# Sampling in a deformable-convolution kernel: two TensorE passes per convolution, step results in two PSUM banks

### Which function is being tuned?

```python
y0f = jnp.floor(sy); x0f = jnp.floor(sx)
dy = sy - y0f; dx = sx - x0f
val = gather(y0, x0, (1 - dy) * (1 - dx)) + gather(y0, x0 + 1, (1 - dy) * dx) \
    + gather(y0 + 1, x0, dy * (1 - dx)) + gather(y0 + 1, x0 + 1, dy * dx)
patches = val.reshape(Bx, C, KK, Hx, Wx)
out = jnp.einsum('bikhw,oik->bohw', patches, weight.reshape(Cout, Cin, KK))
...
f_w = deform_conv2d(xr, off_w, w_dcnw, b_dcnw)
f_h = deform_conv2d(xr, off_h, w_dcnh, b_dcnh)
```

### What was edited?

Each convolution is done in two passes: four samples with five blocks, then six samples with eight blocks. Samples are made ten ahead of the step in place of six. The nine taps of a sample are laid in two PSUM banks in place of three: for five rows, five taps in each bank, the tenth place kept at zero, so that VectorE multiplies 900 elements in place of 810; for six rows 4.5 taps in each, where tap 4 is sampled as two matmuls of three rows. The transposes' results and the sums take two banks each. A pair of hats is released after the first tap of the next sample, the last pair of a pass at the first convolution matmul, in place of at the first convolution matmul each time. The additions of the row weights are two a tile in place of four, and the loads and stores of the running sums move later in a tile.

```diff
-    RP, AHEAD, LEAD = 8, 12, 6
+    RP, AHEAD, LEAD = 8, 12, 10
     EXTRA = AHEAD // 2 + 1
     LEN = TAPS * CG
-    NPR = NG // 2
-    pieces = [range(2 * LEN * g // 128, 2 * LEN * (g + 1) // 128) for g in range(NPR - 1)]
-    pieces.append(range(2 * LEN * (NPR - 1) // 128, NCK))
+    passes = [(0, 4, range(5)), (4, 6, range(5, NCK))]
...
-        VA = p.sb([128, 2, NG * LEN])
-        VT = p.sb([128, 2, 3, 128])
+        VA = p.sb([128, 2, NCK * 128])
+        VT = p.sb([128, 8, 128])
         ACC = p.sb([128, 3, 2, CM])
         FT = p.sb([HM, 2, 4, 128])
         QX = p.sb([W, 1])
-        PT = [p.ps([128, 3, 512]) for _ in range(2)]
-        PR = p.ps([128, 512])
-        PF = p.ps([128, 512])
+        PT = [p.ps([128, 2, 512]) for _ in range(2)]
+        PR = p.ps([128, 2, 512])
+        PF = p.ps([128, 2, 512])
...
+        def spread(nr):
+            if nr == 5:
+                return [(t, 0, 5, t // 5, t % 5 * 5) for t in range(TAPS)]
+            return [(t, 0, 6, 0, 6 * t) for t in range(4)] + [(4, 0, 3, 0, 24), (4, 3, 3, 1, 0)] + \
+                [(t, 0, 6, 1, 6 * t - 27) for t in range(5, TAPS)]
...
-                        sum_load(i, 2 + b * NT + y)
                         for q in range(10):
                             pair_load((10 * i + q) % RP, b, y, q)
                             if q == 0 and i % 3 == 0:
                                 chunk_load(i, b, e.snap(near * (4 * (y // 3) + PADT - 6) + w * STEP + 3))
-                            if q == 3:
+                            if q == 4:
+                                sum_load(i, 2 + b * NT + y)
+                            if q == 9:
                                 done = b * NT + y if i >= 2 else e.snap(((w + 31) >> 5) * NRB + (b * NT + y))
                                 store_tile(i, done, s_st[i % 2])
...
-                def sample(m):
+                def sample(m, freed=0):
                     i, j, g = m // NB % NRB, m % NB, m % NG
                     if j == 0 and i % 3 == 0:
                         e.wait_ge(s_xw[i // 3 % 2], 16).then_inc(s_xw[i // 3 % 2], -16)
                     e.wait_ge(s_hx, 1).then_inc(s_hx, -1)
                     nr = depth(m)
-                    for t in range(TAPS):
+                    for t, r, count, bank, at in spread(nr):
                         for h in range(2):
-                            o, first = 64 * h, BASES[i % 3][h] + t // 3
-                            ins = e.matmul(PT[j % 2][o:o + 64, t // 3, t % 3 * nr * CG:(t % 3 + 1) * nr * CG],
+                            o, first = 64 * h, BASES[i % 3][h] + t // 3 + r
+                            ins = e.matmul(PT[j % 2][o:o + 64, bank, at * CG:(at + count) * CG],
                                            HX[:, m // 2 % RP, m % 2, t * 128 + o:t * 128 + o + 64],
-                                           XW[:, i // 3 % 2, first:first + nr, g * CG:(g + 1) * CG],
+                                           XW[:, i // 3 % 2, first:first + count, g * CG:(g + 1) * CG],
                                            start=True, stop=True, tile_position=(0, o))
+                            if t == 0 and h == 1 and freed:
+                                ins.then_inc(s_free, 1)
                     ins.then_inc(s_t, 1)
 
-                def turn_sum(i, conv):
+                def turn_sum(i, conv, bank=1):
 
                     for h in range(2):
-                        ins = e.transpose(PR[0:HM, (2 + h) * 128:(3 + h) * 128], ACC[:, i % 3, conv, h * HM:(h + 1) * HM],
-                                          k.ident[:, :])
+                        ins = e.transpose(PR[0:HM, bank, (2 + h) * 128:(3 + h) * 128],
+                                          ACC[:, i % 3, conv, h * HM:(h + 1) * HM], k.ident[:, :])
                     return ins
 
+                e.wait_ge(s_ps, 2).then_inc(s_ps, -2)
                 for m in range(2):
                     sample(m)
                 for m in range(2, LEAD):
                     e.wait_ge(s_pt, 1).then_inc(s_pt, -1)
-                    if m % 2:
-                        e.sem_inc(s_free, 1)
-                    sample(m)
+                    sample(m, m % 2 == 0)
+                e.wait_ge(s_pt, 2)
+                e.sem_inc(s_free, 1)
                 e.wait_ge(s_w, 16).then_inc(s_w, -16)
 
                 def body(b, y2, w):
-                    for n in range(0, NBB, 2):
-                        conv, g = n // NG % 2, n % NG // 2
-                        e.wait_ge(s_va, 2).then_inc(s_va, -2)
-                        for u, c in enumerate(pieces[g]):
-                            o = min(128, NG * LEN - 128 * c)
-                            ins = e.transpose(PR[0:o, u * 128:(u + 1) * 128],
-                                              VA[:, n // NG % 2, 128 * c:128 * c + o], k.ident[:, :])
-                        if g == 2:
-                            ins = turn_sum((n - 14) // NB % NRB, conv ^ 1)
-                        ins.then_inc(s_tr, 1)
-                        for m in (n + LEAD, n + LEAD + 1):
-                            e.wait_ge(s_pt, 1).then_inc(s_pt, -1)
-                            sample(m % NBB)
-                        e.wait_ge(s_vt, 1).then_inc(s_vt, -1)
-                        if g == 0:
-                            e.wait_ge(s_ff, 1).then_inc(s_ff, -1)
-                        for u, c in enumerate(pieces[g]):
-                            o = min(128, NG * LEN - 128 * c)
-                            ins = e.matmul(PF[:, conv * CM:(conv + 1) * CM], VT[0:o, n // 2 % 2, u, :],
-                                           WD[0:o, c, conv, :], start=(c == 0), stop=(c == NCK - 1),
-                                           skip_group_check=True)
-                            if u == 0:
-                                ins.then_inc(s_free, 1)
-                        if g == NPR - 1:
-                            ins.then_inc(s_f, 1)
+                    for n in range(0, NBB, NG):
+                        i, conv = n // NB, n // NG % 2
+                        for first, count, blocks in passes:
+                            e.wait_ge(s_va, count).then_inc(s_va, -count)
+                            for u, c in enumerate(blocks):
+                                ins = e.transpose(PR[:, u // 4, u % 4 * 128:(u % 4 + 1) * 128],
+                                                  VA[:, conv, 128 * c:128 * (c + 1)], k.ident[:, :])
+                            if first == 0:
+                                ins = turn_sum((i - 1) % NRB, conv)
+                            ins.then_inc(s_tr, 1)
+                            for m in range(n + first + LEAD, n + first + LEAD + count):
+                                e.wait_ge(s_pt, 1).then_inc(s_pt, -1)
+                                sample(m % NBB, m % 2 == 0 and m > n + first + LEAD)
+                            e.wait_ge(s_vt, 1).then_inc(s_vt, -1)
+                            if first == 0:
+                                e.wait_ge(s_ff, 1).then_inc(s_ff, -1)
+                            for u, c in enumerate(blocks):
+                                o = min(128, NG * LEN - 128 * c)
+                                ins = e.matmul(PF[:, conv, 0:CM], VT[0:o, u, :], WD[0:o, c, conv, :],
+                                               start=(c == 0), stop=(c == NCK - 1), skip_group_check=True)
+                                if u == 0:
+                                    ins.then_inc(s_free, 1)
+                        ins.then_inc(s_f, 1)
...
-                        halve(n + 5)
-
...
+                        halve(n + 9)
...
-                    o, nr = slice(s * (CM // 4), (s + 1) * (CM // 4)), ROWSOF[i % 3]
+                    o, nr = slice(s * HM, (s + 1) * HM), ROWSOF[i % 3]
                     e.tensor_tensor(V[:, 0:CM * nr].rearrange("p (c r) -> p c r", r=nr)[:, o, :],
-                                    OYT[:, i % 2, o].unsqueeze(2).to_broadcast([128, CM // 4, nr]),
-                                    TAB[:, i % 2, 0:nr].unsqueeze(1).to_broadcast([128, CM // 4, nr]), ALU.add)\
+                                    OYT[:, i % 2, o].unsqueeze(2).to_broadcast([128, HM, nr]),
+                                    TAB[:, i % 2, 0:nr].unsqueeze(1).to_broadcast([128, HM, nr]), ALU.add)\
...
-                def unload(n):
+                def unload(i, conv, first, blocks):
                     e.wait_ge(s_tr, 1).then_inc(s_tr, -1)
-                    g = n % NG // 2
-                    if g == 2:
-                        keep_sum((n - 14) // NB % 2, n // NG % 2 ^ 1)
-                    full = sum(128 * (c + 1) <= NG * LEN for c in pieces[g])
-                    ins = e.tensor_copy(VT[:, n // 2 % 2, 0:full, :].rearrange("p u x -> p (u x)"), PR[:, 0:full * 128])
-                    if full < len(pieces[g]):
-                        o = NG * LEN % 128
-                        ins = e.tensor_copy(VT[0:o, n // 2 % 2, full, :], PR[0:o, full * 128:(full + 1) * 128])
-                    ins.then_inc(s_vt, 1)
```

(111 more changed lines are left out.)

### Where does the old version spend its time?

The page is one execution under the profiler, slowest core; times in us unless marked ns, Lnnn a source line. Parts: engine busy times, 40 slices in busy tenths (PEclk is TensorE's granted clock), DMA queues, the critical chain, the costliest instruction groups (busy, mean ns, idle before and its releaser), DMA issues. The chain is left out here.

```text
span 12051.9 us, 337397 instructions
## 1 busy us (share of the span) xinstructions
PE 11074.3 (92%) x133078; PEld 8457.9 (70%) x133078; DVE 9815.6 (81%) x14111; ACT 10353.3 (86%) x10426; POOL 5059.6 (42%) x3633
## 2 busy tenths in 40 slices
PE   6689999999999999999999999850899899999999
PEld 4389999999999999999999984420633455555555
DVE  4578888888888888888888886799878788888888
ACT  3299999999999999999999993596778899998998
POOL 0033333333333433343333430133200588888887
PEclk9899999999999999999999995985999899999999
DMA  6488888888888888888888888444544333333332
GB/s 165 129 223 213 214 218 217 218 214 211 215 214 214 217 216 219 218 219 216 215 216 215 219 205 198 136 163 132 171 150 156 116 101 102 108 101 103 101 101 85
DMA packets 818421, 2128.02 MB, mean 177 GB/s; under 512 B 145699, under 2 KB 414369, under 8 KB 674497
## 3 DMA queue, kind: packets, MB, share of 16 engines
q1 hardware_dynamic: 800912, 2072.13, 64.3%
q10 hardware_dynamic: 15120, 30.71, 0.7%
q0 software_dynamic: 832, 3.59, 0.1%
HBM read 1782.85 MB, written 323.30 MB: 175 GB/s over the span
## 5 line engine op out<-in xcount | busy, mean ns | idle before, releaser
L884 PE MATMUL dc_p<-dc_t 96*64 96x90 f32 (+1 forms) x103896 | 4658.9, 247 | 144.9 <-issue 71.7
L884 PEld LDWEIGHTS dc_p<-dc_t 96*64 96x64 f32 x103896 | 4370.8, 136 | 418.1 <-issue 416.4
L955 POOL TENSOR_TENSOR dc_t<-dc_t 128x324 f32<-128x324 f32 (+1 forms) x2885 | 2591.8, 898 | 4028.3 <-DVEq L1043 2738.2
L1019 DVE TENSOR_TENSOR dc_t<-dc_p,dc_t 128x810 f32<-128x810 f32 (+1 forms) x2886 | 3043.5, 1055 | 896.4 <-DVEq L1016 861.1
L831 ACT ACTIVATE dc_t<-dc_t 96x2304 f32<-96x2304 f32 x1447 | 3189.0, 2204 | 105.6 <-ACTq L830 104.5
L836 ACT ACTIVATE dc_t<-dc_t 96x2304 f32<-96x2304 f32 x1446 | 3049.9, 2109 | 0.0
L2545 DVE TENSOR_TENSOR_SCAN ms_t<-ms_t,ms_p 128x512 f32<-128x512 f32 x1728 | 2127.0, 1270 | 283.7 <-PE ms_p L2487 203.7
L2461 POOL TENSOR_TENSOR ms_t<-ms_t 128x1536 f32<-128x1536 f32 x576 | 1987.9, 3456 | 503.3 <-DVE ms_t L2545 499.6
L2497 PE MATMUL ms_p<-ms_t,top_t 128*128 128x512 f32 x3456 | 1774.7, 596 | 0.0
L925 PE MATMUL dc_p<-dc_t 128*128 128x180 f32 (+1 forms) x7488 | 1536.5, 337 | 3.4 <-issue 2.0
L2487 PEld LDWEIGHTS ms_p<-top_t,ms_t 128*128 128x128 f32 x6912 | 850.9, 141 | 966.4 <-issue 693.8
(11 more groups left out here) (258 smaller groups left out, 9527.7 us busy)
## 6 DMA issues: line engine op xcount, KB each, us to landing
dc_t<-sxd SPq DMA_DIRECT2D x1447, 864.0 KB, 6.1
ms_t<-bcd SPq DMA_DIRECT2D x576, 256.0 KB, 3.3
dc_t<-xrT SPq DMA_DIRECT2D x49, 675.0 KB, 9.7
kvd<-wk_t SPq DMA_DIRECT2D x18, 1536.0 KB, 5.1
szd<-mi_t SPq DMA_DIRECT2D x36, 768.0 KB, 4.4
xvd<-mi_t SPq DMA_DIRECT2D x36, 768.0 KB, 4.8
dld<-mi_t SPq DMA_DIRECT2D x36, 768.0 KB, 3.4
ms_t<-dld SPq DMA_DIRECT2D x36, 768.0 KB, 6.8
```

Source lines behind the costliest of these rows:

```text
L884: ins = e.matmul(PT[j % 2][o:o + 64, t // 3, t % 3 * nr * CG:(t % 3 + 1) * nr * CG], HX[:, m // 2 % RP, m % 2, t * 128 + o:t * 128 + o + 6 ...
L955: e.tensor_tensor(ZH[:, n % 4, :, 0:m], z[:, :, 0:m], z[:, :, nr * CG - m:nr * CG], ALU.add)\
L1019: e.tensor_tensor(Zt[:, n % 4, 0:nr * LEN].rearrange("p (b m i) -> p b m i", b=3, i=CG), PT[n % 2][:, :, 0:3 * nr * CG].rearrange("p b (m ...
```

### What were the times without the change?

| | |
|---|---|
| time, median of 3 runs | 12056.17 us (12046.54 to 12099.12) |
| the profiled execution: its time, its span | 12053.83 us, 12051.9 us |
| PE busy | 11074.3 us (92%) |
| DVE (VectorE) busy | 9815.6 us (81%) |
| ACT (ScalarE) busy | 10353.3 us (86%) |
| POOL (GpSimd) busy | 5059.6 us (42%) |
| mean granted TensorE clock | 0.955 of full speed |
| DMA | 2128.02 MB, mean 177 GB/s |

### What was expected?

TensorE was taken to bound the kernel, ScalarE close behind. Per tile 1.7 - 0.5 - 0.3 = 0.9 us less, 130 us over 144 tiles, plus 35 us less idling, gave 11,890 us, 8 in 10 between 11,730 and 12,080.

### What happened to the run time?

The kernel now needs 1.1% more time.

| | median | against before, fast runs |
|---|---|---|
| before | 12076.92 us (12046.54 to 12099.12, 4 runs) | |
| after | 12212.08 us (12201.97 to 12222.0, 4 runs) | 1.011, 95% interval 1.0094 to 1.0127 |

The change costs 1.1%, about 135 us, where 187 us less than the 12,077 us were forecast, and the time lies above the stated range. The profiled execution of after took 12201.97 us and spans 12200.2 us, at a mean granted clock of 0.956 (0.955 before).

What follows compares the result with a forecast made beforehand.

Steps and rivals of the forecast that it cites:

- The turns: TensorE in the sampling stage: six fewer switches between kinds of work a tile, 0.28 us each, 1.7 us less.
- Four more instructions a six-row sample: TensorE, six-row samples: 0.07 us more each, 20 of them in a third of the tiles, 0.5 us back on average.
- VectorE's total: VectorE per mean tile: wider products add 1.3 us, fewer copies and additions give about 2 us back; total hardly moves.
- The five-row product: VectorE: grows from 810 to 900 elements at 1.05 ns each, 0.09 us longer.
- the copy of 1024 elements: VectorE at the head of a pass: estimated at 1.2 us, delaying the next product.
- The step that failed: Long sample runs with two result buffers: after the head copy's delay they go at VectorE's pace, charged 0.3 us per tile.
- The way to the slower side: Head of four passes a tile: unload and row additions not hidden, 0.6 us extra each, 12,240 us; slower over 0.5%: 0.15.
- ScalarE's cap of 43.5 us a tile: ScalarE in the sampling stage: its unchanged work limits the gain to 43.5 us a tile, from 45.7.
- The sum: Sampling stage: 1.7 - 0.5 - 0.3 = 0.9 us a tile less, 130 us over 144 tiles, plus 35 us.
- The 35 us for less idle time: TensorE: longer slack between steps removes some of the 18 us in 1000 it idles, 35 us less.

### Why was the prediction wrong?

**The main cause, outright.** The kernel is 1.1% slower because runs of four and six samples go through only two PSUM result buffers. A sample can start only when the product of the sample two before it has been made by VectorE. That trip (sample about 1.47 us, 0.30 us to VectorE, product 1.09 us, 0.44 us back over GpSimd) takes 3.30 us for two five-row samples, which TensorE makes in 2.94 us when it needn't wait, and in 2.84 us on average in a run of six with three buffers (six samples in 8.52 us). Ten steps of two samples hid it: after each pair 1.1 to 1.6 us of convolving and transposing followed. With ten steps put back and all else as changed the kernel took 12031 us; with the four passes kept and a third result buffer added (some blocks transposed over others) 11874 us; with both 12018 us. So the passes cost about 180 us with two buffers and give some 140 us with three (170 by the ratios to the kernel before). The time that TensorE spent waiting at the head of a sample was 218.6 us in the kernel after, 36.0 with ten steps and 44.3 with the third buffer.

**The turns, forecast at 1.7 us less a tile: right in kind, too large.** The estimate was 0.28 us for each of six turns. In one five-row convolution all but sampling fell from 6.67 to 6.00 us, 0.22 us for each of three turns. Over the whole stage it fell from 13.57 to 12.22 us a tile, 1.35 us, of which some 0.26 are a wait ahead of sampling that was gone, too, when ten steps were put back; between ten steps and four passes in the same layout it is 1.0 us, 0.17 a turn.

**Four more instructions a six-row sample, forecast at 0.07 us each sample: right in kind, slightly high.** In ten steps of two samples, in the new layout, a six-row pair took 3.58 us against 3.48 before, 0.05 us a sample. This isn't what made the kernel slower.

**VectorE's total, forecast to hardly move: right, and beside the point.** The five-row product went from 0.998 to 1.090 us as forecast, the copy of 1024 elements took 1.23 us (1.2 forecast). VectorE's work is 36.7 us a tile against 37.5 (796.31 us for 434 samples, 820.55 for 438). The share of busy time said that it had room, and it had.

**The step that failed: "with two result buffers a long run of samples then goes at VectorE's pace. I charge 0.3 us per tile for that."** The place was named and the price was 0.3 us where the runs show 2.2: over the whole stage sampling takes 34.36 us a tile, against 32.21 with a third buffer and 32.17 with ten steps of two samples. The failure was to price the run by VectorE's work (1.0 + 0.4 + 1.0 + 0.4 us a pair from start to start, under TensorE's 2.94), not by the time that one buffer needs to come round. The timeline of before had two parts of that loop: a pair's sampling began at 3017.57 us and its first product at 3019.35, and the product took 1.00 us:

```profile
3017.57 3.01 PE L884 MATMUL dc_p<-dc_t 96*64 96x90 f32 x72
...
3019.35 1.00 DVE L1019 TENSOR_TENSOR dc_t<-dc_p,dc_t 128x810 f32<-128x810 f32 x1 [0.70 <-DVEq L1016]
```

Those 2.78 us, 0.09 for the wider product, and any time at all for the way back fill the 2.94; the 0.44 us of the way back were the one unknown, and 0.07 was all that there was to spare. The Trainium skill, in "Perfetto Trace Analysis", section "Optimization Strategy", says that the same gap, repeating on the engine that should be saturated, can mean that there isn't enough SBUF or PSUM for the next tile. By that rule the trace agrees: a gap of 0.27 to 0.29 us, 0.54 at the most, stands between the pairs of the five-row passes shown, and it went with a third buffer.

**The way to the slower side, the unload and row additions at the head of a pass: not the mechanism.** They would have shown as a long first wait in each pass. The first gap of a pass is 0.29 us like those behind it, and 0.44 and 0.54 us where row additions stand ahead; the rest of the loss is spread over all pairs that follow another. That way gave 12,240 us, close to the 12,212 measured, and it was right that TensorE runs out of free result buffers; that its 2.4 us a tile come so near the 2.2 is luck, as they were charged to the head of each pass.

**ScalarE's cap of 43.5 us a tile: not contradicted, and not reached.** In the kernel after ScalarE was busy 937 of 1000 us in place of 952. With three buffers the tile takes 5000 / 2259 x 20 = 44.27 us (by POOL's counts from 1500 to 6500 us) and ScalarE is at 976 of 1000.

**The sum.** 1.7 - 0.5 - 0.3 gave 0.9 us a tile less and 130 us, with 35 us more for smaller idle times, 11,890 us. Measured over the stage: 1.35 us less outside sampling and 2.27 us more in it, 0.9 us a tile more, times 144 some 130 us of the 135. The mis-sized term alone, 2.2 in place of 0.3, turns the sum round. The 35 us for less idle time are of a fitting size only where no pass is long: with ten steps TensorE's idle time before sampling was 91.7 us against 144.9 before, with the four passes 320.8. With ten steps the kernel was 50 us faster than before (12031 against 12082 us), so the other edits together gain that: in the stage 0.26 us a tile, 38 us, and the same 0.26 us went from the waits ahead of sampling where the running sums are transposed. Which edit, the longer lead, the release of the hats, the two banks or the fewer row additions, ended that wait is not separated.

### What carries over to other kernels?

Before making a producer's bursts longer, add up the trip of one buffer (fill, signal, drain, signal back) and compare it with the number of buffers times the time of one fill: here the trip of 3.30 us through a consumer that was only 80% busy paced two fills of 1.47 us each. Where work of another kind stands between short bursts it hides this trip, and taking it out shows it; then another buffer may be needed. A sign of it is that both engines wait for each other once in every round; an added buffer, or a shorter signal path, tells the loop from load. And price a wait over the whole stage: one clean convolution of each row depth, with two and with three buffers, said 2.6 us a tile where the whole stage says 2.2.

### What did the runs show of the hardware?

- From the end of a sample's matmuls (taken as half of a pair's 2.94 us) to the start of VectorE's product on its PSUM result about 0.30 us pass, and from the product's end to the next sample 0.44 us with GpSimd passing the signal on, 0.33 us when VectorE gave it by a one-element memset. More than a fifth of the loop is signalling.
- Splitting a 96x64 by 108-column matmul into two of 54 columns cost about 0.05 us a sample for its four more instructions (a pair 3.58 us against 3.48), with the same columns in all.
- The third buffer needed banks that weren't free. The Trainium skill, in "PSUM — Partial Sum Buffer", section "Specifications (TRN2)", gives eight banks of 2 KiB for each partition. The kernel after uses 2 x 2 + 2 + 2 of them by its allocations, all eight, and three result buffers fitted only by cutting the transposes' results and the sums to one bank each, 6 + 1 + 1.
